# Attention scores as two 64-row products into two PSUM banks, per-tile output copies, and three tiles' softmax shift taken straight from PSUM on VectorE

## The chip, the cores and the metric

The kernel runs on one core of a Trainium2 chip. The metric is the device time of one execution in microseconds (us), as the median of several executions. The engines are named as the profile names them: PE (TensorE, matrix products), PEld (its weight loads), DVE (VectorE), ACT (ScalarE), POOL (GpSimd) and SP (SyncE, which only issues transfers here).

## The reference, cut to what matters

The whole reference is two cross-attention layers and two feed-forward layers with residuals (the first feed-forward is a mixture of experts, the second layer pair works on quantised values). The change touches only the first cross-attention, on 2 x 512 image tokens of 128 values and 2 x 32 text tokens, with 16 heads of 8 values:

```python
q = (x @ Wq + bq).reshape(B, N, NUM_HEADS, HEAD_DIM)      # x is layer-normalised
k = (y @ Wk + bk).reshape(B, M, NUM_HEADS, HEAD_DIM)
v = (y @ Wv + bv).reshape(B, M, NUM_HEADS, HEAD_DIM)
scores = jnp.einsum('bnhd,bmhd->bhnm', q, k) * scale
attn = jax.nn.softmax(scores, axis=-1)
out = jnp.einsum('bhnm,bmhd->bnhd', attn, v).reshape(B, N, IMAGE_DIM)
h = jax.nn.relu(out @ W1 + b1)
return h @ W2 + b2
```

## The kernel before

All work is written out by hand, engine by engine: each engine has its own program, run in the order in which it is written, and engines wait for each other on named semaphores. Nothing reorders work at run time, so what stands behind a waiting instruction waits too.

The 1024 tokens are T = 8 tiles of 128 tokens (tiles 0 to 3 are the first batch entry, 4 to 7 the second). For one tile the attention goes through six steps:

1. **Scores** (PE, L695): the tile's queries `qT` (128 values of all heads by 128 tokens) times `kbd`, a block-diagonal arrangement of the keys (128 by 16 heads x 32 text tokens = 512 columns), into PSUM bank `i % 2`. Then ACT copies the 512 columns into `scores` (a part of the tile `h1T`; L394, semaphore `s_copied`).
2. **Maxima and shift**: DVE takes the 16 maxima of each token (`mx`, L1163), POOL subtracts them (`sd`, L321, semaphore `s_shifted`). Both work on the copy.
3. **Exponentials** (ACT, L427, `ex`).
4. **Transposes** (PE, L709): four 128x128 transposes into bank 2 or 3, copied out by ACT (`exT`, L394).
5. **Outputs** (PE, L719): four products with the values and a column of ones into bank 4 or 5; DVE divides (reciprocal L1178, product L1179, `oN`).
6. **Transposed outputs** (PE, L727): one transpose of `oN` into bank 6 or 7, which hold four tiles each. ACT copies a whole bank (four tiles, 128x512) into `oT` only when its four tiles are done.

PE's loop is a software pipeline. Iteration i does the scores of tile i, the transposes of tile i-2, the outputs of tile i-3 and the transposed outputs of tile i-4, in this order. ACT's iteration i does the copy of scores i, the exponentials of tile i-1 and the copy `exT` of tile i-2. DVE's iteration i does the maxima of tile i and the division of tile i-3; from iteration 4 on it also does other work in between (adding a bias into `xs` at L1167, and scaling weights for a later layer: L1145, L1153, L1187, L1190). Small products that only keep TensorE busy stand in PE's program at several places (`keep_clock`, L648). Behind the loop come the two products of the feed-forward (L737 into banks 0 to 3, L746) and the residual (DVE, L1226), then the rest of the kernel.

An output product of tile t may overwrite its bank once the division of tile t-2 has read it:

```python
if t < 2:
    pe.wait_ge(s["q_ready"], B)
else:
    pe.wait_ge(s["o_ready"], t - 1)
```

Of the kernel before, what the change touches and what calls it, by code (L numbers as in the profile page):

```python
# [12 lines left out]
F32 = mybir.dt.float32  # L13
# [36 lines left out]
TIE_UP = 1.0 + 2.0 ** -22  # L50
X2_DVE = 6
LN1_ACT = (6, 7)
LN1_DVE = tuple(t for t in range(T) if t not in LN1_ACT)
# [35 lines left out]
def build(nc, x, pk_a, pk_c, pk_h, pk_l, pk_f, moe_w1x, moe_w2, out):  # L89
# [7 lines left out]
    with ExitStack() as ctx:  # L97
# [123 lines left out]

        bank = [ctx.enter_context(nc.psum_tensor(f"bank{i}", [P, 512], F32)) for i in range(8)]

        def score_pairs(b):
# [9 lines left out]
        names = ("consts_set tok_ready gates_done kv_psum kbd_ready b2_ready kv_ready bn_done aggr_done var_ready rstd_ready xn_ready xnT_psum xnT_ready "  # L234
                 "q_psum q_ready s_psum s_copied max_ready s_shifted exp_ready exT_psum exT_ready o_psum o_ready oT_psum oT_ready "
                 "ff_hidden_psum ff_hidden_ready ff_psum logits_psum logits_shifted rexp_ready onehot_ready "
                 "route_psum tiles_ready pos_ready slots_abs slot_hot_ready slot1_hot_ready tile_hot_ready row_hot_ready tok_psum idx_ready tilehot_ready texp_ready "
                 "asum_ready wtot_psum thr_ready signs_ready qw_ready "
                 "w4_over w4_abs w4_ready w4T_psum w4T_ready "
                 "xgT_psum xgT_ready h_psum h_ready h_dve_ready y_psum y_ready tok_hot_ready acc_psum x2_ready "  # L240
# [62 lines left out]
        def _(pool):  # L303
# [11 lines left out]

            for i in range(T):
                k = i % 2
                pool.wait_ge(s["max_ready"], i + 1)
# [69 lines left out]
        def _(act):  # L388
# [12 lines left out]
            def normalised(b):  # L401
                act.wait_ge(s["xnT_psum"], b + 1)
                evac(half(xnT, b), bank[2 + b][:]).then_inc(s["xnT_ready"], 1)

            def queries(b):
                act.wait_ge(s["q_psum"], b + 1)
                nc.scalar.activation(half(qT, b), bank[4 + b][:], ACT.Identity, bias=A("bq")).then_inc(s["q_ready"], 1)

            normalised(0)
            queries(0)  # L410
            for i in range(T + 2):
                if i < T:
                    k = i % 2
                    act.wait_ge(s["s_psum"], i + 1)
                    if i >= 2:
                        act.wait_ge(s["s_shifted"], i - 1)
                    evac(scores[:, k].rearrange("p h m -> p (h m)"), bank[k][:]).then_inc(s["s_copied"], 1)
                if i == 1:
                    normalised(1)
                if i == 2:  # L420
                    queries(1)
                if 1 <= i <= T:
                    t = i - 1
                    act.wait_ge(s["s_shifted"], t + 1)
# [197 lines left out]
        def _(pe):  # L622
# [55 lines left out]
            for b in range(B):  # L678
                nc.tensor.matmul(bank[1][:, b * P:(b + 1) * P], A("ctx4", DC)[:, b * P:(b + 1) * P], A("Wv", DC), start=True, stop=False)
                mm = nc.tensor.matmul(bank[1][:, b * P:(b + 1) * P], C("ones", 1), A("bv", 1), start=False, stop=True)  # L680
            mm.then_inc(s["kv_psum"], 1)
            start_clock(2)
            queries(0)
            start_clock(6)
            for i in range(T + 4):
                if i == 2:
                    transpose_half(0, 2, 1)
                if i == 1:
                    pe.wait_ge(s["kv_ready"], 1)
                if i < T:  # L690
                    pe.wait_ge(s["q_ready"], i // HT + 1)
                    pe.wait_ge(s["kbd_ready"], i // HT + 1)
                    if i >= 2:
                        pe.wait_ge(s["s_copied"], i - 1)
                    nc.tensor.matmul(bank[i % 2][:], tok(qT, i), kbd[:, i // HT].rearrange("p h m -> p (h m)"),  # L695
                                     start=True, stop=True).then_inc(s["s_psum"], 1)
                if i == 2:
                    queries(1)
                if i == T + 1:
                    pe.wait_ge(d_h, 16)  # L700
                    pe.wait_ge(s["s_copied"], T)
# [27 lines left out]
            pe.wait_ge(s["s_copied"], T)  # L729
            pe.wait_ge(s["exT_ready"], T)  # L730
# [18 lines left out]

            pe.wait_ge(s["w4_ready"], 1)  # L750
            for c in range(IC):
# [321 lines left out]
        def _(dve):  # L1073
# [62 lines left out]
            for b in range(B):  # L1136
                v.tensor_tensor(vx[:, b, :, 0:HC * DH], bank[1][:, b * P:(b + 1) * P].rearrange("p (c k) -> p c k", c=NC),
                                C("vmask")[:, 0:HC * DH].unsqueeze(1).broadcast_to([P, NC, HC * DH]), ALU.mult)
# [18 lines left out]
            for i in range(T + 3):  # L1157
                if i < T:
                    k = i % 2
                    dve.wait_ge(s["s_copied"], i + 1)  # L1160
                    if i >= 2:
                        dve.wait_ge(s["s_shifted"], i - 1)
                    v.tensor_reduce(mx[:, k, :], scores[:, k], AX, ALU.max).then_inc(s["max_ready"], 1)  # L1163
# [24 lines left out]
                if i == 8:  # L1188
                    dve.wait_ge(s["dve_chain"], w_inverse)
                    v.tensor_tensor(blocks(wv[:]), blocks(pf[:]), spread(winv[:], BLK), ALU.mult).then_inc(s["w4_over"], 1)  # L1190
# [3 lines left out]
            dve.wait_ge(s["w4_over"], 1)  # L1194
            link(v.tensor_tensor(wtr[:], wv[:], wab[:], ALU.add))
# [577 lines left out]
```

## Time and profile before

| | |
|---|---|
| median of 3 runs | 175.83 us (175.6 to 176.51) |
| the profiled execution | 175.58 us, of which 173.8 us are the span that the profile shows |
| PE busy | 161.2 us, 93% of the span |
| DVE busy | 132.3 us, 76% |
| ACT busy | 86.0 us, 49% |
| POOL busy | 65.7 us, 38% |
| the attention loop | about 12.9 to 35.2 us of the span |

The span runs from the first to the last instruction of the profiled execution; the other 1.78 us of its time lie around it. The shares are averages over the whole kernel. What a change of the attention loop can do is read between 12.9 and 41 us: which instruction starts late there, and what released it. A PE product of fp32 values shows as two records ("x2" for one product), since it is carried out in two passes; a transpose is one record. A record of PE ends later than the next one starts, so distances between starts are the price of a PE instruction.

### The profile page before, as it was taken

The numbers are of one execution on the slowest core, as the hardware profiler recorded it, in microseconds if no ns is written. First come the engines' busy times: TensorE is split into PE (matmuls) and PEld (weight loads), VectorE is DVE, ScalarE is ACT, GpSimd is POOL, SyncE is SP. The second block draws the span as 40 slices with busy tenths as digits, with TensorE's granted clock in tenths as the row PEclk, the third lists the DMA queues.
The fourth block names the chain that finished last, engine by engine and source line by source line (L and its number), as shares of the span: only waits on it lengthen the run. The fifth ranks groups of instructions, "written<-read, shape, count | busy, mean of one in ns | idle before, by whom it ended". The sixth has DMA issues, their size and how long they took to land.

```text
span 173.8 us, 3353 instructions
## 1 busy us (share of the span) xinstructions
PE 161.2 (93%) x1051; PEld 111.7 (64%) x1051; DVE 132.3 (76%) x458; ACT 86.0 (49%) x213; POOL 65.7 (38%) x73
## 2 busy tenths in 40 slices
PE   7999999999999989999999888999989988889974
PEld 5764678758665979999999335564325435346753
DVE  0585498897978479977663986753889999999992
ACT  3025876769447234333330183312399455667821
POOL 0224574000300777777760530000000265896830
PEclk9999999999999999999999999999999999999999
DMA  5999800000111876777513000000000000000102
GB/s 180 379 346 334 227 0 2 2 4 0 60 60 18 241 240 189 227 224 200 148 45 124 0 2 0 4 0 0 2 0 0 4 0 0 2 0 0 30 17 77
DMA packets 8658, 14.73 MB, mean 85 GB/s; under 512 B 945, under 2 KB 4145, under 8 KB 8513
## 3 DMA queue, kind: packets, MB, share of 16 engines
q1 hardware_dynamic: 7696, 12.44, 23.2%
q0 software_dynamic: 800, 1.64, 3.3%
q10 hardware_dynamic: 144, 0.43, 0.8%
q8 instruction: 9, 0.15, 0.3%
q14 instruction: 9, 0.07, 0.1%
HBM read 12.15 MB, written 2.36 MB: 84 GB/s over the span
## 4 chain that ended last, share of the span: by engine, by line
PE 45%; DVE 31%; issue 6%; DMA 6%; ACT 6%; POOL 5%; SPq 0%; DVEq 0%; POOLq 0%; ACTq 0%
PE bank L648 6%; PE bank L835 5%; PE bank L719 4%; PE bank L846 4%; POOL y_tokens L340 3%; PE bank L695 3%; PE bank L1030 3%; DVE st L1094 2%; DMA xs<-in_x 2%; DVE hmax L1523 2%; DMA h1T<-y_tokens 2%; PE bank L746 2%; PE bank L737 2%; PE bank L709 2%; DVE xn L1117 2%
## 5 line engine op out<-in xcount | busy, mean ns | idle before, releaser
L648 PE MATMUL bank<-ph 128*128 128x512 f16 x169 | 42.7, 379 | 1.1 <-DVE xs L1426 0.8
L310 POOL TENSOR_TENSOR rs<-ve,mhalf 128x4 f32<-128x4 f32 x8 | 8.4, 1045 | 60.6 <-DVE ve L1101 60.6
L648 PEld LDWEIGHTS bank<-ph 128*128 128x128 f16 x169 | 16.0, 99 | 16.7 <-DVE xs L1426 1.7
L327 POOL DMA_INDIRECT xg<-x_tokens,idx x13 | 13.6, 1045 | 14.1 <-DVE idx L1297 10.4
L846 PE MATMUL bank<-w,hT 128*128 x120 | 16.0, 276 | 0.7 <-ACT hT L502 0.7
L835 PE MATMUL bank<-xgT,w1t 128*128 128x128 f32 x120 | 16.2, 278 | 0.0
L846 PEld LDWEIGHTS bank<-w,hT 128*128 128x128 f32 x120 | 14.6, 192 | 0.9 <-issue 0.9
L835 PEld LDWEIGHTS bank<-xgT,w1t 128*128 128x128 f32 x120 | 14.6, 192 | 0.1
L340 POOL DMA_INDIRECT y_tokens<-xg,tok_of x12 | 12.7, 1060 | 3.7 <-issue 2.7
L394 ACT ACTIVATE xgT<-bank 128x128 f32<-128x128 f32 x15 | 4.2, 277 | 18.9 <-PE bank L827 15.1
L1326 DVE TENSOR_SCALAR hT<-bank,w1t 128x128 f32<-128x128 f32 x30 | 9.1, 344 | 5.6 <-PE bank L835 5.5
L321 POOL TENSOR_TENSOR sd<-h1T,mx 128x512 f32<-128x512 f32 x8 | 9.3, 1169 | 9.2 <-DVE mx L1163 9.2
L1094 DVE BATCH_NORM_STATS2 st<-xs 128x6 f32<-128x128 f32 x32 | 7.2, 281 | 5.2 <-DMA xs<-in_x 5.0
L502 ACT ACTIVATE hT<-bank,w1t 128x128 f32<-128x128 f32 x30 | 9.3, 365 | 1.6 <-PE bank L835 1.6
L1163 DVE TENSOR_REDUCE mx<-h1T 128x16 f32<-128x512 f32 x8 | 5.5, 684 | 5.6 <-ACT h1T L394 5.6
L457 ACT ACTIVATE xn<-xs,negm 128x128 f32<-128x128 f32 x10 | 3.4, 392 | 12.9 <-DVE negm L1111 12.9
L665 PE MATMUL bank<-blank 128*128 128x256 f16 x56 | 8.3, 311 | 1.0 <-POOL blank L305 1.0
L394 ACT ACTIVATE h1T<-bank 128x512 f32<-128x512 f32 (+1 forms) x12 | 6.3, 525 | 4.4 <-PE bank L695 3.4
L695 PE MATMUL bank<-kbd,qT 128*128 128x512 f32 x16 | 8.2, 605 | 0.1
L719 PE MATMUL bank<-vx,exT 128*128 128x36 f32 x64 | 8.1, 274 | 0.0
L665 PEld LDWEIGHTS bank<-blank 128*128 128x128 f16 x56 | 6.1, 113 | 3.0 <-POOL blank L305 1.0
L719 PEld LDWEIGHTS bank<-vx,exT 128*128 128x128 f32 x64 | 7.8, 192 | 0.2
(291 smaller groups left out, 365.3 us busy)
## 6 DMA issues: line engine op xcount, KB each, us to landing
w1t<-in_moe_w1x SPq DMA_DIRECT2D x15, 322.0 KB, 3.8
pl<-in_pk_l SPq DMA_DIRECT2D x1, 1284.5 KB, 8.9
pf<-in_pk_f SPq DMA_DIRECT2D x1, 560.0 KB, 10.1
xs<-in_x SPq DMA_DIRECT2D x2, 256.0 KB, 4.4
y_tokens<-blank SPq DMA_DIRECT2D x1, 512.0 KB, 11.1
x_tokens<-xn SPq DMA_DIRECT2D x2, 256.0 KB, 2.0
h1T<-y_tokens SPq DMA_DIRECT2D x2, 256.0 KB, 3.2
pa<-in_pk_a ACTq DMA_DIRECT2D x1, 420.0 KB, 3.6
```

The costliest lines, as they stand in the source:

```text
L321: nc.gpsimd.tensor_tensor(sd[:, k], scores[:, k], spread(mx[:, k, :], M), ALU.subtract).then_inc(s["s_shifted"], 1)
L327: nc.gpsimd.indirect_dma_start(out=xg[:, t, :], out_offset=None, in_=x_tokens, in_offset=bass.IndirectOffsetOnAxis(ap=idx[:, t:t + 1], axi ...
L340: nc.gpsimd.indirect_dma_start(out=y_tokens, out_offset=bass.IndirectOffsetOnAxis(ap=tok_of[:, t:t + 1], axis=0), in_=xg[:, t, :], in_offs ...
L394: return nc.scalar.activation(dst, src, ACT.Copy)
L502: nc.scalar.activation(hT[:, t % 2, c, :], bank[t % 2][:, c * P:(c + 1) * P], ACT.Relu, bias=w1t[:, t, HID + D + c:HID + D + c + 1]).then_ ...
L648: nc.tensor.matmul(bank[k][:].rearrange("p (a b) -> p a b", b=P), HF("ones"), HF("ones").unsqueeze(1).broadcast_to([P, 4, P]), start=True, ...
L665: nc.tensor.matmul(bank[7][:, 0:2 * D], zeros[:, 0:P], zeros, start=True, stop=True)
L695: nc.tensor.matmul(bank[i % 2][:], tok(qT, i), kbd[:, i // HT].rearrange("p h m -> p (h m)"), start=True, stop=True).then_inc(s["s_psum"], 1)
L719: mm = nc.tensor.matmul(bank[4 + t % 2][:, c * VW:(c + 1) * VW], tok(exT[:, t % 2], c), vx[:, t // HT, c, :], start=True, stop=True)
L835: mm = nc.tensor.matmul(out[:, c * P:(c + 1) * P], w1t[:, t, c * P:(c + 1) * P], xgT[:, t, :], start=True, stop=True)
L846: mm = nc.tensor.matmul(bank[2 + t % 2][:, 0:D], hT[:, t % 2, c, :], w2[:, bass.ds(e, 1), c, :].rearrange("p a d -> p (a d)"), start=(c == ...
L1094: v.bn_stats(st[:, t, :], xs[:, t, :]).then_inc(s["bn_done"], 1)
```

## The change

The scores of a tile become two products of 64 rows each. Heads 0 to 7 live in rows 0 to 63 of `qT` and `kbd`, heads 8 to 15 in rows 64 to 127, and the block-diagonal arrangement is zero elsewhere, so each half needs its own 64 rows and its own 256 columns only. Both halves go to a bank each: banks 0 and 1 for even tiles, 6 and 7 for odd ones. This takes the banks in which the transposed outputs stood, so these now go into free columns of the bank of the outputs (4 or 5), and ACT copies them tile by tile (`head_outputs`, 128x128). An output product must now wait until the transposed output of tile t-2 has been copied (`oT_ready`) and no longer only until it was divided (`o_ready`). For the tiles 1, 3 and 5 (`DIRECT`) ACT does not copy the scores and POOL does not shift them; DVE takes the maxima and subtracts them straight from PSUM. The semaphore `w4_over` becomes a first step of `w4_ready`, and the projected values go through bank 6 in place of 1.

```diff
+DIRECT = (1, 3, 5)
...
+        psum = ctx.enter_context(nc.psum_tensor("psum", [P, 8, 512], F32))
+        bank = [psum[:, i] for i in range(8)]
+        def score_banks(t):
+            return psum[:, 6 * (t % 2):6 * (t % 2) + 2, 0:H * M // 2]
...
+            def head_outputs(t):
+                act.wait_ge(s["oT_psum"], t + 1)
+                evac(oT[:, t * P:(t + 1) * P], bank[4 + t % 2][:, NC * VW:NC * VW + P]).then_inc(s["oT_ready"], 1)
...
             for i in range(T + 2):
-                if i < T:
+                if i < T and i not in DIRECT:
                     k = i % 2
                     act.wait_ge(s["s_psum"], i + 1)
                     if i >= 2:
-                        act.wait_ge(s["s_shifted"], i - 1)
-                    evac(scores[:, k].rearrange("p h m -> p (h m)"), bank[k][:]).then_inc(s["s_copied"], 1)
+                        wait_shifted(i - 2)
+                    evac(scores[:, k].rearrange("p (g h) m -> p g (h m)", g=2), score_banks(i)).then_inc(s["s_copied"], 1)
+                if i >= 5:
+                    head_outputs(i - 5)
...
-            for b in range(B):
-                act.wait_ge(s["oT_psum"], HT * (b + 1))
-                evac(half(oT, b), bank[6 + b][:]).then_inc(s["oT_ready"], 1)
-                if b == 0:
-                    act.wait_ge(s["w4_over"], 1)
+            for t in range(T - 3, T):
+                head_outputs(t)
+                if t == T - 3:
+                    act.wait_ge(s["w4_ready"], 1)
                     nc.scalar.activation(wab[:], wv[:], ACT.Abs, scale=2.0 ** 22).then_inc(s["w4_abs"], 1)
...
-                        pe.wait_ge(s["s_copied"], i - 1)
-                    nc.tensor.matmul(bank[i % 2][:], tok(qT, i), kbd[:, i // HT].rearrange("p h m -> p (h m)"),
-                                     start=True, stop=True).then_inc(s["s_psum"], 1)
+                        wait_scores_read(i - 2)
+                    for g in range(2):
+                        rows, heads = slice(g * P // 2, (g + 1) * P // 2), slice(g * H // 2, (g + 1) * H // 2)
+                        mm = nc.tensor.matmul(score_banks(i)[:, g], tok(qT[rows], i),
+                                              kbd[rows, i // HT, heads].rearrange("p h m -> p (h m)"), start=True, stop=True)
+                    mm.then_inc(s["s_psum"], 1)
...
-                        pe.wait_ge(s["o_ready"], t - 1)
+                        pe.wait_ge(s["oT_ready"], t - 1)
...
-                    nc.tensor.transpose(tok(bank[6 + t // HT], t % HT), oN[:, t, :], ident).then_inc(s["oT_psum"], 1)
+                    nc.tensor.transpose(bank[4 + t % 2][:, NC * VW:NC * VW + P], oN[:, t, :], ident).then_inc(s["oT_psum"], 1)
...
-                pe.wait_ge(s["oT_ready"], b + 1)
+                pe.wait_ge(s["oT_ready"], HT * (b + 1))
...
             for i in range(T + 3):
-                if i < T:
+                if i in DIRECT:
                     k = i % 2
-                    dve.wait_ge(s["s_copied"], i + 1)
+                    dve.wait_ge(s["s_psum"], i + 1)
+                    direct = score_banks(i).rearrange("p g (h m) -> p g h m", m=M)
+                    shares = mx[:, k, :].rearrange("p (g h) -> p g h", g=2)
+                    link(v.tensor_reduce(shares, direct, AX, ALU.max))
                     if i >= 2:
-                        dve.wait_ge(s["s_shifted"], i - 1)
+                        dve.wait_ge(s["exp_ready"], i - 1)
+                    v.tensor_tensor(sd[:, k].rearrange("p (g h) m -> p g h m", g=2), direct,
+                                    shares.unsqueeze(3).broadcast_to([P, 2, H // 2, M]), ALU.subtract).then_inc(s["s_direct"], 1)
+                elif i < T:
```

How the order of instructions moves is seen at two places. The first is PE's iteration 6, before the change: scores of tile 6 into bank 0, transposes of tile 4, outputs of tile 3, transposed output of tile 2.

```order
L695 MATMUL bank0<-kbd,qT 128x512 [waits s_copied,kbd_ready,q_ready]
L709 MATMUL bank2<-pc,ex 128x128 [waits exT_ready,exp_ready]
L709 MATMUL bank2<-pc,ex 128x128 x3
L719 MATMUL bank5<-vx,exT 128x36 [waits o_ready,exT_ready]
L719 MATMUL bank5<-vx,exT 128x36 x3
L727 MATMUL bank6<-pc,oN 128x128 [waits o_ready]
```

The same iteration with the change (all banks are now slices of one tensor `psum`; L723 is the scores, L738 the transposes, L748 the outputs, L756 the transposed output):

```order
L723 MATMUL psum<-kbd,qT 128x256 [waits s_copied,kbd_ready,q_ready]
L723 MATMUL psum<-kbd,qT 128x256
L738 MATMUL psum<-pc,ex 128x128 [waits exT_ready,exp_ready]
L738 MATMUL psum<-pc,ex 128x128 x3
L748 MATMUL psum<-vx,exT 128x36 [waits oT_ready,exT_ready]
L748 MATMUL psum<-vx,exT 128x36 x3
L756 MATMUL psum<-pc,oN 128x128 [waits o_ready]
```

The scores are two instructions of 256 columns, and the outputs wait for a copy of ACT in place of a division of DVE. The second place is ACT's program from the copy of the scores of tile 6 to the last exponentials, before the change:

```order
L394 ACTIVATE h1T<-bank0 128x512 [waits s_shifted,s_psum]
L427 ACTIVATE ex<-sd 128x512 [waits exT_psum,s_shifted]
L394 ACTIVATE exT<-bank2 128x512 [waits o_psum,exT_psum]
L394 ACTIVATE h1T<-bank1 128x512 [waits s_shifted,s_psum]
L427 ACTIVATE ex<-sd 128x512 [waits exT_psum,s_shifted]
L394 ACTIVATE exT<-bank3 128x512 [waits o_psum,exT_psum]
L427 ACTIVATE ex<-sd 128x512 [waits exT_psum,s_shifted]
```

and with it (L401 copies, L447 takes the exponentials; `oT` from `psum` is the new copy of one tile's transposed output):

```order
L401 ACTIVATE h1T<-psum 128x512 [waits s_shifted,s_psum]
L401 ACTIVATE oT<-psum 128x128 [waits oT_psum]
L447 ACTIVATE ex<-sd 128x512 [waits exT_psum,s_direct]
L401 ACTIVATE exT<-psum 128x512 [waits o_psum,exT_psum]
L401 ACTIVATE h1T<-psum 128x512 [waits s_direct,s_psum]
L401 ACTIVATE oT<-psum 128x128 [waits oT_psum]
L447 ACTIVATE ex<-sd 128x512 [waits exT_psum,s_shifted]
L401 ACTIVATE exT<-psum 128x512 [waits o_psum,exT_psum]
L401 ACTIVATE oT<-psum 128x128 [waits oT_psum]
L447 ACTIVATE ex<-sd 128x512 [waits exT_psum,s_shifted]
```

Behind the copy of the scores of tiles 6 and 7 there now stands the copy of the transposed output of tiles 1 and 2, and that of tile 3 stands ahead of the last exponentials.

## Rows read from the trace of the kernel before

**Rows 1.** Busy time by engine, 18 to 30 us: PE, PEld, DVE, ACT, POOL, clock, DMA.

```profile
18.00:30.00 12.00, 11.94 (x81) 9.00 (x79) 8.61 (x20) 9.14 (x18) 6.76 (x6) 1.00 0.24 68
```

**Rows 2.** Chain that ended last: start, us, engine and line.

```profile
25.77 0.44 PE bank L709 x4
26.20 0.82 PE bank L719 x8
```

**Rows 3.** Timeline of PE: start, us, engine line op, then shape and count.

```profile
17.66 1.02 PE L695 MATMUL bank<-kbd,qT 128*128 128x512 f32 x2
...
25.60 0.60 PE L709 MATMUL bank<-pc,ex 128*128 128x128 f32 x4
26.04 0.98 PE L719 MATMUL bank<-vx,exT 128*128 128x36 f32 x8
26.85 0.31 PE L727 MATMUL bank<-pc,oN 128*128 128x128 f32 x1
26.99 1.02 PE L695 MATMUL bank<-kbd,qT 128*128 128x512 f32 x2
27.86 0.60 PE L709 MATMUL bank<-pc,ex 128*128 128x128 f32 x4
...
29.71 1.07 PE L719 MATMUL bank<-vx,exT 128*128 128x36 f32 x8
30.62 0.31 PE L727 MATMUL bank<-pc,oN 128*128 128x128 f32 x1
...
31.21 0.66 PE L709 MATMUL bank<-pc,ex 128*128 128x128 f32 x4
31.71 1.07 PE L719 MATMUL bank<-vx,exT 128*128 128x36 f32 x8
32.61 0.31 PE L727 MATMUL bank<-pc,oN 128*128 128x128 f32 x1
32.76 0.98 PE L719 MATMUL bank<-vx,exT 128*128 128x36 f32 x8
```

**Rows 4.** Timeline of PE where products of 96 rows and of 1 row alternate.

```profile
9.57 0.48 PE L680 MATMUL bank<-pa,pc 1*128 1x128 f32 x2
9.98 0.49 PE L679 MATMUL bank<-pa 96*128 96x128 f32 x2
```

**Rows 5.** Timeline of ACT: copies, exponentials, and one copy of 128x128.

```profile
17.02 0.58 ACT L394 ACTIVATE h1T<-bank 128x512 f32<-128x512 f32 x1
17.50 0.68 ACT L407 ACTIVATE qT<-bank,pa 128x512 f32<-128x512 f32 x1
18.07 0.63 ACT L427 ACTIVATE ex<-sd 128x512 f32<-128x512 f32 x1
...
24.73 0.63 ACT L427 ACTIVATE ex<-sd 128x512 f32<-128x512 f32 x1 [0.59 <-POOL sd L321]
...
25.80 0.60 ACT L394 ACTIVATE h1T<-bank 128x512 f32<-128x512 f32 x1
...
58.00 0.28 ACT L394 ACTIVATE xgT<-bank 128x128 f32<-128x128 f32 x1 [1.25 <-PE bank L819]
```

**Rows 6.** Timeline of DVE.

```profile
22.52 1.27 DVE L1167 SCALAR_TENSOR_TENSOR xs<-pa,tg,xs 128x1024 f32<-128x1024 f32 x1
...
28.68 0.69 DVE L1163 TENSOR_REDUCE mx<-h1T 128x16 f32<-128x512 f32 x1 [0.43 <-ACT h1T L394]
...
29.60 0.29 DVE L1179 TENSOR_TENSOR oN<-bank,rd 128x128 f32<-128x128 f32 x1
...
40.83 0.75 DVE L1226 SCALAR_TENSOR_TENSOR xs<-bank,tg,xs 128x512 f32<-128x512 f32 x1 [0.69 <-PE bank L746]
...
119.58 0.69 DVE L1145 TENSOR_REDUCE amh<-bank 128x1 f32<-128x512 f32 x1 [2.32 <-PE bank L958]
```

**Rows 7.** Timeline of POOL.

```profile
22.68 2.02 POOL L321 TENSOR_TENSOR sd<-h1T,mx 128x512 f32<-128x512 f32 x1 [1.17 <-DVE mx L1163]
...
29.45 1.05 POOL L321 TENSOR_TENSOR sd<-h1T,mx 128x512 f32<-128x512 f32 x1 [1.21 <-DVE mx L1163]
```

More of the change, by code:

```diff
@@ L220, in build @@
         hqT = spare[:, 6 * I4:6 * I4 + 2 * IC * P].rearrange("p (k c n) -> p k c n", k=2, c=IC)
-        bank = [ctx.enter_context(nc.psum_tensor(f"bank{i}", [P, 512], F32)) for i in range(8)]
+        psum = ctx.enter_context(nc.psum_tensor("psum", [P, 8, 512], F32))
+        bank = [psum[:, i] for i in range(8)]
+        def score_banks(t):
+            return psum[:, 6 * (t % 2):6 * (t % 2) + 2, 0:H * M // 2]
         def score_pairs(b):
@@ L234, in build @@
         names = ("consts_set tok_ready gates_done kv_psum kbd_ready b2_ready kv_ready bn_done aggr_done var_ready rstd_ready xn_ready xnT_psum xnT_ready "
[L235 removed]
+                 "q_psum q_ready s_psum s_copied max_ready s_shifted s_direct exp_ready exT_psum exT_ready o_psum o_ready oT_psum oT_ready "
                  "ff_hidden_psum ff_hidden_ready ff_psum logits_psum logits_shifted rexp_ready onehot_ready "
@@ L238, in build @@
                  "asum_ready wtot_psum thr_ready signs_ready qw_ready "
-                 "w4_over w4_abs w4_ready w4T_psum w4T_ready "
+                 "w4_abs w4_ready w4T_psum w4T_ready "
                  "xgT_psum xgT_ready h_psum h_ready h_dve_ready y_psum y_ready tok_hot_ready acc_psum x2_ready "
@@ L314, in _ @@
                 rstd(0, b)
-            for i in range(T):
+            copied = [t for t in range(T) if t not in DIRECT]
+            for n, i in enumerate(copied):
                 k = i % 2
-                pool.wait_ge(s["max_ready"], i + 1)
+                pool.wait_ge(s["max_ready"], n + 1)
                 if i >= 2:
@@ L407, in queries, with wait_shifted @@
                 nc.scalar.activation(half(qT, b), bank[4 + b][:], ACT.Identity, bias=A("bq")).then_inc(s["q_ready"], 1)
+            def wait_shifted(t):
+                if t in DIRECT:
+                    act.wait_ge(s["s_direct"], DIRECT.index(t) + 1)
+                else:
+                    act.wait_ge(s["s_shifted"], t + 1 - len([d for d in DIRECT if d < t]))
             normalised(0)
@@ L423, in _ @@
                     t = i - 1
-                    act.wait_ge(s["s_shifted"], t + 1)
+                    wait_shifted(t)
                     if t >= 2:
@@ L678, in _ @@
             for b in range(B):
-                nc.tensor.matmul(bank[1][:, b * P:(b + 1) * P], A("ctx4", DC)[:, b * P:(b + 1) * P], A("Wv", DC), start=True, stop=False)
-                mm = nc.tensor.matmul(bank[1][:, b * P:(b + 1) * P], C("ones", 1), A("bv", 1), start=False, stop=True)
+                nc.tensor.matmul(bank[6][:, b * P:(b + 1) * P], A("ctx4", DC)[:, b * P:(b + 1) * P], A("Wv", DC), start=True, stop=False)
+                mm = nc.tensor.matmul(bank[6][:, b * P:(b + 1) * P], C("ones", 1), A("bv", 1), start=False, stop=True)
             mm.then_inc(s["kv_psum"], 1)
@@ L684, in _, with wait_scores_read @@
             start_clock(6)
+            def wait_scores_read(t):
+                if t in DIRECT:
+                    pe.wait_ge(s["s_direct"], DIRECT.index(t) + 1)
+                else:
+                    pe.wait_ge(s["s_copied"], t + 1 - len([d for d in DIRECT if d < t]))
             for i in range(T + 4):
@@ L700, in _ @@
                     pe.wait_ge(d_h, 16)
-                    pe.wait_ge(s["s_copied"], T)
+                    wait_scores_read(T - 2)
                     keep_clock(2, 0)
@@ L726, in _ @@
                     pe.wait_ge(s["o_ready"], t + 1)
-                    nc.tensor.transpose(tok(bank[6 + t // HT], t % HT), oN[:, t, :], ident).then_inc(s["oT_psum"], 1)
-            pe.wait_ge(s["s_copied"], T)
+                    nc.tensor.transpose(bank[4 + t % 2][:, NC * VW:NC * VW + P], oN[:, t, :], ident).then_inc(s["oT_psum"], 1)
+            wait_scores_read(T - 1)
             pe.wait_ge(s["exT_ready"], T)
@@ L748, in _ @@
             keep_clock(6, 6)
-            pe.wait_ge(s["w4_ready"], 1)
+            pe.wait_ge(s["w4_ready"], 2)
             for c in range(IC):
@@ L1136, in _ @@
             for b in range(B):
-                v.tensor_tensor(vx[:, b, :, 0:HC * DH], bank[1][:, b * P:(b + 1) * P].rearrange("p (c k) -> p c k", c=NC),
+                v.tensor_tensor(vx[:, b, :, 0:HC * DH], bank[6][:, b * P:(b + 1) * P].rearrange("p (c k) -> p c k", c=NC),
                                 C("vmask")[:, 0:HC * DH].unsqueeze(1).broadcast_to([P, NC, HC * DH]), ALU.mult)
@@ L1157, in _ @@
             for i in range(T + 3):
-                if i < T:
+                if i in DIRECT:
                     k = i % 2
-                    dve.wait_ge(s["s_copied"], i + 1)
+                    dve.wait_ge(s["s_psum"], i + 1)
+                    direct = score_banks(i).rearrange("p g (h m) -> p g h m", m=M)
+                    shares = mx[:, k, :].rearrange("p (g h) -> p g h", g=2)
+                    link(v.tensor_reduce(shares, direct, AX, ALU.max))
                     if i >= 2:
-                        dve.wait_ge(s["s_shifted"], i - 1)
+                        dve.wait_ge(s["exp_ready"], i - 1)
+                    v.tensor_tensor(sd[:, k].rearrange("p (g h) m -> p g h m", g=2), direct,
+                                    shares.unsqueeze(3).broadcast_to([P, 2, H // 2, M]), ALU.subtract).then_inc(s["s_direct"], 1)
+                elif i < T:
+                    k = i % 2
+                    before = len([d for d in DIRECT if d < i])
+                    dve.wait_ge(s["s_copied"], i + 1 - before)
+                    if i - 2 >= 0 and i - 2 not in DIRECT:
+                        dve.wait_ge(s["s_shifted"], i - 1 - len([d for d in DIRECT if d < i - 2]))
                     v.tensor_reduce(mx[:, k, :], scores[:, k], AX, ALU.max).then_inc(s["max_ready"], 1)
@@ L1189, in _ @@
                     dve.wait_ge(s["dve_chain"], w_inverse)
-                    v.tensor_tensor(blocks(wv[:]), blocks(pf[:]), spread(winv[:], BLK), ALU.mult).then_inc(s["w4_over"], 1)
+                    v.tensor_tensor(blocks(wv[:]), blocks(pf[:]), spread(winv[:], BLK), ALU.mult).then_inc(s["w4_ready"], 1)
             dve.wait_ge(s["w4_abs"], 1)
             link(v.tensor_scalar(wab[:], wab[:], 1.25 * 2.0 ** 22, None, ALU.max))
-            dve.wait_ge(s["w4_over"], 1)
+            dve.wait_ge(s["w4_ready"], 1)
             link(v.tensor_tensor(wtr[:], wv[:], wab[:], ALU.add))
```

## The prediction, made blind

> **What bounds the kernel now.** I read the busy times of the attention loop first. From 18 to 30 us PE is busy 11.94 of 12 us, at a granted clock of 1.00 (2.4 GHz, the upper of its two levels), while ACT and DVE reach 9.1 and 8.6 us [rows 1]. The chain of waits agrees: through the loop it runs on PE alone, from transposes to outputs without another engine between [rows 2]. So here whatever lengthens PE's iteration lengthens the kernel.
>
> The timeline of PE then gives the price of each step as the distance between starts: transposes 0.44 (25.60 to 26.04), outputs 0.81, transposed output 0.14, scores 0.87 (26.99 to 27.86), together 2.26 us an iteration [rows 3]. Behind the loop the delay is not absorbed: the residual at L1226 is DVE's first work there that needs the feed-forward, and it waits 0.69 us for PE [rows 6]. DVE's work before it stands behind the last division, which shifts with PE.
>
> **The score step.** Two passes over 512 columns become four over 256. One after another they cost the same 0.87. If the second half, which uses other rows of the array, may run beside the first, the cost falls: with records in program order (both passes of the first half, then both of the second) the second half's first pass can start with the first half's second one, so three passes' time out of four, 0.65. If the halves ran wholly side by side it would be 0.43. No product of before uses rows 64 to 127 alone, so no row decides between these.
>
> What rows do show is the price of changing the number of rows. At 9.57 us a product of 1 row follows one of 96, and at 9.98 the next of 96 follows: 0.41 us for two passes of 128 columns [rows 4]. Two records of that width cost 0.22 elsewhere (four transposes in 0.44 [rows 3]). So about 0.2 us goes with each change. The score step now has two, from 128 rows to 64 and back: 0.4. Whether going from rows 0 to 63 to rows 64 to 127 counts as a third change no row shows; I take none, as the width stays. If it counted, 0.2 more on four tiles would make the sum below 2.7 in place of 1.9. By the Trainium skill (TensorEngine Tiling (Array Packing), Tiling Modes, Key Properties) a change of the tiling mode drains the engine and a change of the tile alone does not: the pair would pay on entry and exit and nothing between, and the sum would stay 1.9.
>
> I take 0.65 + 0.4 = 1.05 us, 0.18 more than before: the rows give the switch, and program order gives the overlap. The ends are 0.43 (wholly side by side, no switch price) and 0.87 + 0.4 = 1.27 (no overlap).
>
> **Tile by tile.** Tiles 0 to 3: the first transposes wait for ACT, whose copy at 17.02, queries at 17.50 and exponentials at 18.07 (done 18.70) follow each other without a gap [rows 5]. The fourth score step starts at 17.66 [rows 3] and would end at 18.71: hidden by that wait, 0. If the step cost 1.27 it would show 0.2; a first tile that ends early could give 0.43.
>
> Tiles 4 and 5: nothing hides them, 2 x 0.18 = 0.36.
>
> **The new wait.** Outputs of tile t now wait for ACT's copy of the transposed output of tile t-2. In iterations 6 and 7 this copy stands in ACT's program right behind the copy of that same iteration's scores. From the end of the score step PE has only the transposes (0.44) to do; ACT starts its copy 0.20 after PE has gone on (25.60 to 25.80 [rows 3, 5]), holds for 0.48 (17.02 to 17.50), and then copies 128x128 in 0.28 (58.00) [rows 5], and I add 0.05 for the signal: 1.01. The exit switch lies under this. The stretch from scores to outputs was 0.87 + 0.44 = 1.31 and becomes 0.2 + 0.65 + 1.01 = 1.86: 0.55 each, 1.1 for the two. Behind the waiting outputs stand the transposed output and the next scores, and so all of ACT and DVE.
>
> In iteration 5 ACT has no score copy (tile 5 is direct), so its small copy is early: 0. In iteration 8 the copy can only follow the transposed output just before: 0.20 + 0.28 + 0.05 = 0.53 against transposes of 0.44, 0.1. In iteration 10 nothing lies between the transposed output of tile 5 and the outputs of tile 7, which followed at 0.15 (32.61, 32.76 [rows 3]): the whole 0.53.
>
> Against this, three small waits at the loop's end vanish in the new ones: 29.71 to 30.62 and 31.71 to 32.61 hold 0.09 more than a plain output step, 31.21 to 31.71 holds 0.06 more than transposes [rows 3]. I take 0.2 off.
>
> **What costs nothing.** The direct tiles take three copies from ACT, three shifts from POOL and give DVE three subtractions of about 0.75 us (nearest: 128x512 from PSUM with a second tensor, 0.75); the maxima cost the same from PSUM (0.69) as from SBUF (0.69) [rows 6]. Cover: DVE waits 0.43 before the maxima of an iteration [rows 6], and PE's own lengthening adds more. Without that cover the division would be late by up to 0.3 per direct tile, and the transposed output behind it. The freed bank is needed two iterations later, over 4 us. A shift on POOL once took 2.02 beside DVE's long addition of SBUF tensors (22.52) and 1.05 beside a division that reads PSUM (29.45, 29.60) [rows 6, 7]; the new subtraction is of the second kind, so I give POOL no loss. The copy of the last transposed outputs is smaller than the old one, but only the second half of the feed-forward needs it, 1.7 us (two 0.87 steps) behind the first: 0. The renamed semaphore and the value bank: 0.
>
> **Sum.** 0.36 + 1.1 + 0.1 + 0.53 - 0.2 = 1.9 us. The profiled execution took 175.58 (span 173.8), which gives 177.5. The median of the runs shown is 0.25 above it, so I forecast 177.7.
>
> **Rivals.** *Wholly side by side, switches paid*: a step of 0.83 in place of 1.05. Four tiles less 0.22 each: +1.0, 176.8. The Trainium skill (TensorE: Matmul & The Clock Gate, Packing small matmuls) describes such halves as starting some 4 ns apart; by it this rival would be the case, as an estimate. Against it speaks the order of the passes: two of the same rows stand together.
>
> *Wholly side by side, switches free* (not slower): the step is 0.43. Then tile 0 gains 0.43, tiles 4 and 5 0.44 each, iterations 6 and 7 lose only 0.43 + 1.01 - 1.31 = 0.13 each, and with 0.1 + 0.53 - 0.2 the plain sum is -0.6: 175.2. Part of it meets a floor: POOL's slow shift of tile 4 ends the exponentials at 25.36 (24.73 + 0.63), 0.24 before the transposes that use them [rows 5, 3]; this turns it to about 0, 175.8. It decides below a step of 0.55 (the plain sum is 5 steps less 2.78). Rows 4 speak against it.
>
> *No overlap at all*, that is, the split does not do what it could: step 1.27, so 0.22 more on tiles 4 to 7 and 0.2 to 0.4 at the entry: +3.0, 178.8. Speaking for it: nothing in this trace shows two products at once.
>
> **How the numbers follow.** Measurements of this kernel tell a change from none at about 0.5%, 0.88 us. Forecast 0.46 (its own range 177.0 to 178.4), no overlap 0.21, side by side with switches 0.13, side by side with free switches 0.15, and 0.05 for a gain that I do not see, such as ACT's freed time reaching PE. Slower: 0.46 + 0.21 and most of the 0.13, 0.78. Same: the free switches and the rest of the 0.13, less a little, 0.16. Faster: 0.06. The range reaches from just under the floor case, 175.7, to no overlap with some late division, 179.2; outside lie the gain that I do not see and part of the free-switch case.
>
> **What would show it.** The four passes of a tile: the second half's first record starting about 0.2 after the first's first one, the transposes starting 1.05 after the first pass; 0.43, 0.83 or 1.27 tell the rivals. Outputs of tiles 3, 4 and 7 with PE idle about 0.5 before them, released by ACT's copy of `oT`; almost none before those of tiles 2 and 6. DVE's subtraction at three times 0.7 to 0.8. The last division 1.9 us later than before, and L1226 later by the same. I am wrong if the outputs wait for something else, if the step costs under 0.6, or if DVE becomes the one that others wait for.

## The result and the profile after

The change makes the kernel slower by 0.9%. Eleven executions had a median of 178.06 us (176.65 to 183.99) against 175.70 us (175.31 to 178.18) for eleven of the kernel before. In four of the eleven the granted clock was below full for a while; without these the ratio is 1.0088 (95% interval 1.0057 to 1.0119), some 1.5 us. The profile that came with this timing is one of the four, so the attention stage is read below from the same kernel run again (177.07 us, 176.77 to 177.63; ratio 1.0082, 1.0051 to 1.0113), whose profiled execution took 176.92 us with a span of 175.0.

Busy times from 18 to 30 us come first, in the columns of [rows 1].

```profile
18.00:30.00 12.00, 10.88 (x85) 8.64 (x84) 9.23 (x19) 8.29 (x19) 4.89 (x4) 1.00 0.25 69
```

PE was busy 11.94 of these 12 us and now is 10.88: it waits. The timeline of PE shows where. Scores are now L723, transposes L738, outputs L748, transposed output L756, feed-forward L766.

```profile
18.32 0.66 PE L738 MATMUL psum<-pc,ex 128*128 128x128 f32 x4 [0.29 <-ACT ex L447]
...
22.62 0.66 PE L738 MATMUL psum<-pc,ex 128*128 128x128 f32 x4
23.12 0.98 PE L748 MATMUL psum<-vx,exT 128*128 128x36 f32 x8
...
24.17 0.70 PE L723 MATMUL psum<-kbd,qT 64*128 64x256 f32 x4
24.80 0.66 PE L738 MATMUL psum<-pc,ex 128*128 128x128 f32 x4
25.92 1.05 PE L748 MATMUL psum<-vx,exT 128*128 128x36 f32 x8 [0.46 <-ACT oT L401]
26.81 0.31 PE L756 MATMUL psum<-pc,oN 128*128 128x128 f32 x1
27.05 0.70 PE L723 MATMUL psum<-kbd,qT 64*128 64x256 f32 x4
27.68 0.66 PE L738 MATMUL psum<-pc,ex 128*128 128x128 f32 x4
28.70 1.05 PE L748 MATMUL psum<-vx,exT 128*128 128x36 f32 x8 [0.37 <-ACT oT L401]
...
29.73 0.60 PE L738 MATMUL psum<-pc,ex 128*128 128x128 f32 x4
...
33.06 0.31 PE L756 MATMUL psum<-pc,oN 128*128 128x128 f32 x1
33.83 1.05 PE L748 MATMUL psum<-vx,exT 128*128 128x36 f32 x8 [0.46 <-ACT oT L401]
...
36.37 3.60 PE L766 MATMUL psum<-oT,pa 128*128 128x512 f32 x8
```

Three starts of the kernel before answer to the second transposes, the scores of tile 6 and the feed-forward:

```profile
18.75 0.66 PE L709 MATMUL bank<-pc,ex 128*128 128x128 f32 x4
...
24.74 1.02 PE L695 MATMUL bank<-kbd,qT 128*128 128x512 f32 x2
...
35.23 1.02 PE L737 MATMUL bank<-oT,pa 128*128 128x512 f32 x2
```

PE is ahead by 0.43 us at the second transposes and by 0.57 at the scores of tile 6, behind by 0.06 at those of tile 7 (26.99 in [rows 3]), and behind by 1.14 at the feed-forward. The three waits for ACT's copy `oT`, before the outputs of tiles 3, 4 and 7, eat the lead and more. The chain that ended last no longer runs on PE alone:

```profile
21.96 2.03 POOL sd L328
...
25.03 0.58 ACT h1T L401
25.61 0.18 ACT oT L401
25.79 0.14 issue
25.92 1.05 PE psum L748 x8
```

On DVE the direct subtraction takes 0.69, and the residual is later by 1.15 us than in [rows 6] (40.83), still waiting the same 0.69 for PE:

```profile
15.53 0.69 DVE L1195 TENSOR_TENSOR sd<-psum,mx 128x512 f32<-128x512 f32 x1
...
41.98 0.75 DVE L1266 SCALAR_TENSOR_TENSOR xs<-psum,tg,xs 128x512 f32<-128x512 f32 x1 [0.69 <-PE psum L775]
```

The delay is not absorbed later either: the residual behind the expert stage starts at 97.85 in place of 96.58, 1.27 later.

**What I had not foreseen: the clock.** In three of the eleven executions the mean granted clock was 0.96, and they took 183.2 to 184.0 us. Stretches of the first profile of the changed kernel (181.4 us span; the columns are those of [rows 1], so the clock stands third from the end):

```profile
26.00:28.00 2.00, 2.00 (x16) 1.55 (x17) 1.66 (x4) 0.99 (x3) 1.05 (x1) 1.00 0.02 4
28.00:30.00 2.00, 1.63 (x10) 1.42 (x8) 0.69 (x1) 1.51 (x4) 0.87 (x1) 0.66 0.00 0
30.00:35.00 5.00, 5.00 (x24) 4.46 (x24) 3.07 (x8) 1.67 (x4) 0.18 (x1) 0.50 0.00 0
...
45.00:50.00 5.00, 5.00 (x38) 4.11 (x38) 3.09 (x16) 4.63 (x15) 0.00 (x0) 1.00 0.00 0
```

Its PE is level with the other execution up to the outputs of tile 4, which come right after the second wait:

```profile
28.65 1.89 PE L748 MATMUL psum<-vx,exT 128*128 128x36 f32 x8 [0.37 <-ACT oT L401]
```

The same eight records took 1.05 at 28.70 above. The clock went from 1.00 to 0.50, that is from 2.4 to 1.2 GHz, right behind the two waits, and was back at 1.00 by 45 us. None of the 62 executions of the kernel before that were timed beside it took more than 178.7 us or had a mean clock below 0.98.

### The profile page after: what moved, and what is told of

It reads as the page before. It is cut to its first block, busy times and chain, and to the rows that moved or that the text cites. A ratio compares the mean times of both kernels' runs of the same rounds, so it can differ in the third digit from the quotient of the medians.

```text
span 181.4 us, 3383 instructions
## 1 busy us (share of the span) xinstructions
PE 166.6 (92%) x1067; PEld 117.0 (65%) x1067; DVE 134.3 (74%) x461; ACT 85.2 (47%) x216; POOL 62.1 (34%) x70
## 4 chain that ended last, share of the span: by engine, by line
PE 46%; DVE 30%; ACT 6%; issue 6%; DMA 5%; POOL 5%; ACTq 0%; DVEq 0%; POOLq 0%
PE psum L667 7%; PE psum L864 5%; PE psum L875 5%; PE psum L748 5%; POOL y_tokens L347 2%; PE psum L1059 2%; DVE st L1123 2%; DMA xs<-in_x 2%; DVE hmax L1563 2%; PE psum L775 2%; PE psum L766 2%; DVE xn L1146 2%; POOL sd L328 2%; PE psum L848 2%; DMA h1T<-y_tokens 2%
## 5 line engine op out<-in xcount | busy, mean ns | idle before, releaser
L667 PE MATMUL psum<-ph 128*128 128x512 f16 x169 | 44.6, 392 | 1.4 <-DVE xs L1466 1.0
L667 PEld LDWEIGHTS psum<-ph 128*128 128x128 f16 x169 | 16.4, 102 | 17.6 <-DVE xs L1466 2.0
L875 PE MATMUL psum<-w,hT 128*128 x120 | 16.0, 277 | 0.7 <-DVE hT L1366 0.7
L864 PE MATMUL psum<-xgT,w1t 128*128 128x128 f32 x120 | 16.2, 279 | 0.0
L875 PEld LDWEIGHTS psum<-w,hT 128*128 128x128 f32 x120 | 14.6, 192 | 1.0 <-issue 0.9
L864 PEld LDWEIGHTS psum<-xgT,w1t 128*128 128x128 f32 x120 | 14.6, 192 | 0.1
L1366 DVE TENSOR_SCALAR hT<-psum,w1t 128x128 f32<-128x128 f32 x30 | 9.1, 345 | 5.9 <-PE psum L864 5.7
L401 ACT ACTIVATE xgT<-psum 128x128 f32<-128x128 f32 x15 | 4.2, 277 | 19.1 <-PE psum L856 16.4
L748 PE MATMUL psum<-vx,exT 128*128 128x36 f32 x64 | 11.4, 337 | 1.3 <-ACT oT L401 1.3
L748 PEld LDWEIGHTS psum<-vx,exT 128*128 128x128 f32 x64 | 11.1, 261 | 2.0 <-issue 2.0
L521 ACT ACTIVATE hT<-psum,w1t 128x128 f32<-128x128 f32 x30 | 9.3, 365 | 1.6 <-PE psum L864 1.6
```

Source lines behind the costliest of these rows:

```text
L521: nc.scalar.activation(hT[:, t % 2, c, :], bank[t % 2][:, c * P:(c + 1) * P], ACT.Relu, bias=w1t[:, t, HID + D + c:HID + D + c + 1]).then_ ...
L667: nc.tensor.matmul(bank[k][:].rearrange("p (a b) -> p a b", b=P), HF("ones"), HF("ones").unsqueeze(1).broadcast_to([P, 4, P]), start=True, ...
L864: mm = nc.tensor.matmul(out[:, c * P:(c + 1) * P], w1t[:, t, c * P:(c + 1) * P], xgT[:, t, :], start=True, stop=True)
L875: mm = nc.tensor.matmul(bank[2 + t % 2][:, 0:D], hT[:, t % 2, c, :], w2[:, bass.ds(e, 1), c, :].rearrange("p a d -> p (a d)"), start=(c == ...
```

## The experiments

All ratios are to the kernel before on the same chip; "the change" is the kernel above.

**The change again.** No edit.

> The change itself once more, for a profile in which the clock stays at 1.00. Theory A (the new waits of the outputs for ACT's copy of the transposed output cost the time): PE idle 0.5 to 0.6 us before the outputs of tiles 3 and 4 and about 0.5 before those of tile 7, 1.6 in all, the score step at 0.74 (0.64 from its first pass to the transposes, 0.1 ahead of it) against 0.87 before; 177.2 us. Theory B (the split itself costs it, by its switches between 64 and 128 rows): the same time, with the score step at 1.05 or more and smaller waits.

Measured 177.07 us, shown above. All six executions had a clock of 0.999 or 1.00, so the loss of 0.8% exists without any fall of the clock. That fits the first of the two theories: the waits are there, and the score step is no longer than before.

**Scores whole again.** The split alone is undone, so the scores of a tile are one product into one bank again; everything else of the change stays.

```diff
-return psum[:, 6 * (t % 2):6 * (t % 2) + 2, 0:H * M // 2]
+return psum[:, 6 * (t % 2)].rearrange("p (g n) -> p g n", g=2)
...
-for g in range(2):
-    rows, heads = slice(g * P // 2, (g + 1) * P // 2), slice(g * H // 2, (g + 1) * H // 2)
-    mm = nc.tensor.matmul(score_banks(i)[:, g], tok(qT[rows], i),
-                          kbd[rows, i // HT, heads].rearrange("p h m -> p (h m)"), start=True, stop=True)
+mm = nc.tensor.matmul(psum[:, 6 * (i % 2)], tok(qT, i), kbd[:, i // HT].rearrange("p h m -> p (h m)"),
+                      start=True, stop=True)
```

> The split alone is undone: one product of 128 rows and 512 columns into one bank, all else as in the change. Theory A: the score step goes back to 0.87, the first tile is 0.4 later, tiles 4 and 5 0.13 each; the waits stay; about 0.8 us slower than the change, 178.0. Theory B: faster than the change by the switches, 175.7 to 176.2.

Measured 178.03 us (177.49 to 178.59), ratio 1.0131 (1.0099 to 1.0163). Timeline of PE:

```profile
18.70 0.65 PE L736 MATMUL psum<-pc,ex 128*128 128x128 f32 x4
...
22.44 1.02 PE L721 MATMUL psum<-kbd,qT 128*128 128x512 f32 x2
23.30 0.60 PE L736 MATMUL psum<-pc,ex 128*128 128x128 f32 x4
...
26.66 1.05 PE L746 MATMUL psum<-vx,exT 128*128 128x36 f32 x8 [0.51 <-ACT oT L401]
```

The step is 0.86 again, and the waits stay. The feed-forward starts at 37.33, 0.96 behind the change. So the split is worth about 1 us and is not what makes the change slow; I had costed it as a loss.

**Both halves on the same rows.** Each half reads rows 0 to 63, so the two products need the same rows of the array; their number, size and banks stay. The scores of heads 8 to 15 are left out by this (they come out as zero).

```diff
-rows, heads = slice(g * P // 2, (g + 1) * P // 2), slice(g * H // 2, (g + 1) * H // 2)
+rows, heads = slice(0, P // 2), slice(g * H // 2, (g + 1) * H // 2)
```

> Both halves of the scores read rows 0 to 63 (so the scores of heads 8 to 15 come out as zero and the computation of these heads is left out); number, size and banks of the products stay. Theory A (the score step is short because two halves on different rows go through the array at once): the distance from a tile's first score pass to the transposes grows from 0.64 to 1.05 or 1.1, on the first tile and tiles 4 to 7: about 2.1 us over the change, 179.2. Rival (products of 64 rows are short by themselves): 177.1, as the change.

Measured 179.94 us (179.38 to 187.21, four executions, one of them at a mean clock of 0.954), ratio 1.0215 (1.0159 to 1.0271). Timeline of PE:

```profile
23.47 1.13 PE L723 MATMUL psum<-kbd,qT 64*128 64x256 f32 x4
24.52 0.66 PE L738 MATMUL psum<-pc,ex 128*128 128x128 f32 x4
```

The step is 1.05, as against 0.63 of the same form in the change. The four passes of one tile grouped by line (shortest, median, longest ns; then first and last start), on the same rows:

```profile
L723 PE MATMUL psum<-kbd,qT x4: 376/376/480, 23.5 to 24.2; 64*128 64x256 f32 x4
```

and in the change:

```profile
L723 PE MATMUL psum<-kbd,qT x4: 376/428/480, 24.2 to 24.5; 64*128 64x256 f32 x4
```

On the same rows the starts are spread over 0.7 us, in the change over 0.3. A narrow window of the timeline shows the passes of one tile two by two; these rows are of the first profile of the changed kernel, while its clock was still at 1.00:

```profile
24.11 0.49 PE L723 MATMUL psum<-kbd,qT 64*128 64x256 f32 x2
...
24.43 0.38 PE L723 MATMUL psum<-kbd,qT 64*128 64x256 f32 x2
24.75 0.33 PE L738 MATMUL psum<-pc,ex 128*128 128x128 f32 x1
```

The four passes go as two pairs, 0.32 apart. A pair lasts 0.49 and its longest pass 0.48, so the two starts of a pair are at most 0.01 apart. Two passes on the same rows do not do that, so a pair is one pass of each half: different rows let the halves run side by side. That the measured 1.05 equals my forecast for the change is a coincidence: it is two halves one after the other plus 0.18, and not 0.65 + 0.4.

**The small copy first.** ACT does the copy of the transposed output ahead of the copy of the scores.

```diff
 for i in range(T + 2):
+    if i >= 5:
+        head_outputs(i - 5)
     if i < T and i not in DIRECT:
         ...
-    if i >= 5:
-        head_outputs(i - 5)
```

> The order in ACT's program alone is changed: in each iteration the copy of the transposed output stands ahead of the copy of the scores. Theory A: the waits before the outputs of tiles 3 and 4 are gone, that of tile 7 stays: 0.8 to 1.1 us faster than the change, 176.1 to 176.4, and the granted clock stays at 1.00 throughout. Theory B: no more than 0.2 faster than the change.

Measured 176.43 us (175.28 to 178.09, twelve executions), ratio 1.0034 (1.0011 to 1.0057). Timeline of PE:

```profile
25.46 1.05 PE L748 MATMUL psum<-vx,exT 128*128 128x36 f32 x8
...
32.88 1.05 PE L748 MATMUL psum<-vx,exT 128*128 128x36 f32 x8 [0.46 <-ACT oT L401]
...
35.42 3.60 PE L766 MATMUL psum<-oT,pa 128*128 128x512 f32 x8
```

The waits of tiles 3 and 4 are gone but for 0.2 at tile 3 (0.64 from its transposes to its outputs, 24.82 to 25.46), that of tile 7 stays, and the feed-forward starts 0.95 earlier than in the change. That shows that the order on ACT, with the 512-column copy ahead of the 128-column one, makes these two waits.

**Late tiles apart as well.** The same, and the transposed outputs of tiles 4 and 5 go into banks 6 and 7, whose scores have been read by then, so that outputs 6 and 7 wait for the division only.

```diff
+def transposed(t):
+    return bank[6 + t % 2][:, 0:P] if t in (4, 5) else bank[4 + t % 2][:, NC * VW:NC * VW + P]
...
-pe.wait_ge(s["oT_ready"], t - 1)
+pe.wait_ge(s["oT_ready" if t < 6 else "o_ready"], t - 1)
...
+if t == 4:
+    wait_scores_read(T - 1)
```

> On top of the copy standing first, the transposed outputs of tiles 4 and 5 go into banks 6 and 7, which no scores need any more, so the outputs of tiles 6 and 7 wait for a division again and not for a copy. Theory A: the wait of 0.46 before the outputs of tile 7 goes, and with it 0.6 us: 175.6 to 175.9, no different from before. Rival (the wait only uncovers another, DVE's division or the exponentials): 176.3.

Measured 175.38 us (175.18 to 176.11), ratio 0.9976 (0.9937 to 1.0016). Timeline of PE:

```profile
32.18 0.98 PE L752 MATMUL psum<-vx,exT 128*128 128x36 f32 x8
...
34.65 3.60 PE L772 MATMUL psum<-oT,pa 128*128 128x512 f32 x8
```

The third wait is gone too, and the feed-forward starts 0.58 earlier than in the kernel before. Without its waits the change gains in its stage. A second timing:

> The version with the small copy ahead of the score copy and the late transposed outputs in banks 6 and 7, once more with more runs. By its stage (feed-forward 0.58 us earlier than before) 0.4 to 0.8 us under before, a ratio of about 0.997; rival: the landing of the expert stage's last scatter hides it, 0.999 to 1.002.

Measured 176.00 us (175.05 to 176.95, twelve executions), ratio 0.9990 (0.9959 to 1.0020): no change that can be told in the whole, although the residual starts at 40.07 here.

**No direct tiles.** The small copy first, with all eight tiles copied by ACT and shifted by POOL.

```diff
-DIRECT = (1, 3, 5)
+DIRECT = ()
```

> On top of the copy standing first, no tile is direct: all eight take ACT's copy and POOL's shift. If the direct tiles are worth little by themselves, since PE sets the pace: 176.3 to 176.8. If ACT's freed time is what keeps the new copies off PE's way: over 177.

Measured 178.24 us (176.79 to 178.70), ratio 1.0109 (1.006 to 1.0158). Timeline of PE:

```profile
35.43 3.60 PE L766 MATMUL psum<-oT,pa 128*128 128x512 f32 x8
```

The feed-forward starts 0.01 from where it does with direct tiles, and the residual too (41.03 and 41.02). So, with the small copy first, they are worth nothing in this stage. The time itself missed the 176.3 to 176.8 that was expected for that case. The median is 1.8 us longer than with them, in another timing. That arises behind 41 us: the profile has a longer landing of the last scatter (4.12 against 3.73) and a fall of the clock near 101 us (one of its 40 slices at 0.7). Four of the six executions took 178.2 to 178.7 and two 176.8, two of the four at a full clock. Whether the difference hangs on the direct tiles stays open.

**Filled waits.** Two small products that only keep PE busy stand in each wait of tiles 3 and 4 of the change. PE first waits for the transfer that brings their operand (`d_h`).

```diff
+if i == 6:
+    pe.wait_ge(d_h, 16)
...
+if t in (3, 4):
+    keep_clock(2, 2 + t % 2)
 pe.wait_ge(s["oT_ready"], t - 1)
```

> Two products that only keep TensorE busy (0.43 us together) are put into each of the two waits ahead of the outputs of tiles 3 and 4; they write a bank that is free there. Theory A, with the idle stretches as what precedes the fall of the clock: the granted clock stays at 1.00 in every run, and the time is that of the change in its undisturbed runs, 177.2 (0 to 0.2 more). Rival: the clock falls in part of the runs all the same, as the score steps of 64 rows are still there.

Measured 177.09 us (176.70 to 177.56), ratio 1.0079 (1.0050 to 1.0109), clock 0.998 to 1.00 in all six. The change on the same chip fell in none of its six either, so this told nothing about the clock.

**Longer waits, empty and filled.** The first kernel lengthens the two waits by a 512-column copy on ACT that nobody reads; the second adds four small products on PE in each of them, with the same wait for `d_h` (all that stands behind the first dots in the edit).

```diff
+if i in (6, 7):
+    evac(junk[:, 0:512], pa[:, 0:512])
 if i >= 5:
     head_outputs(i - 5)
...
+if i == 6:
+    pe.wait_ge(d_h, 16)
...
+if t in (3, 4):
+    keep_clock(4, 2 + t % 2)
```

> The changed kernel with one more 512-column copy on ACT, whose output nobody reads, ahead of the oT copy in iterations 6 and 7, so that PE's idle time before the outputs of tiles 3 and 4 grows from about 0.4 to about 1.0 us each. Theory (the granted clock falls in some executions because of these idle times): the stage is about 1.0 to 1.2 us longer (about 178.2), and more executions than with the change alone show a mean clock near 0.95 and some 6 us more. Rival (the falls do not hang on these idle times): 178.2 and no more such executions than before.

> The same with four small products on PE (about 0.86 us) inside each of these two waits, so that the wait is as long but PE is hardly idle in it. Theory (idle time brings the clock down): the same feed-forward start within 0.2 us as with the longer wait alone, about 178.2, and a mean clock of 0.99 to 1.00 in every execution. Rival: executions at 0.95 are as frequent as with the longer wait alone.

The empty ones: 185.58 us (184.09 to 187.33), ratio 1.0514 (1.0450 to 1.0578), mean clock 0.945 to 0.954 in all six. The filled ones: 178.37 us (177.87 to 178.48), ratio 1.0120 (1.0074 to 1.0167), 0.998 to 1.00 in all six. Timeline of PE with the empty waits:

```profile
26.45 1.05 PE L750 MATMUL psum<-vx,exT 128*128 128x36 f32 x8 [0.98 <-ACT oT L401]
...
29.75 1.89 PE L750 MATMUL psum<-vx,exT 128*128 128x36 f32 x8 [0.89 <-ACT oT L401]
```

and its stretches:

```profile
28.00:30.00 2.00, 1.11 (x10) 0.70 (x6) 0.81 (x2) 1.68 (x4) 0.28 (x1) 0.91 0.00 0
30.00:35.00 5.00, 5.00 (x24) 4.66 (x25) 1.97 (x8) 2.28 (x6) 0.77 (x1) 0.50 0.00 0
```

Timeline of PE with the filled waits:

```profile
28.73 1.03 PE L669 MATMUL psum<-ph 128*128 128x512 f16 x4
29.68 1.08 PE L754 MATMUL psum<-vx,exT 128*128 128x36 f32 x8
```

and its stretches:

```profile
28.00:30.00 2.00, 2.00 (x15) 1.10 (x11) 0.83 (x2) 1.65 (x4) 0.26 (x1) 1.00 0.00 0
30.00:35.00 5.00, 4.52 (x38) 3.95 (x37) 3.68 (x10) 3.38 (x9) 0.79 (x1) 1.00 0.02 5
```

The outputs of tile 4 start at the same time (29.75 and 29.68), but take 1.89 against 1.08, and the clock is 0.50 against 1.00 afterwards. PE's idle time in these waits, not the delay, brings the clock down: six of six against none of six. With the change's own waits, half as long, it happened in 3 of 17 executions, in one of four of the kernel on the same rows (its two waits were 0.36 each), and in none of six with whole scores (0.51 each).

**No filler before the feed-forward.** The version with late tiles apart, without the three small products of `keep_clock(3, 2)` (0.65 us) just ahead of the feed-forward.

```diff
-keep_clock(3, 2)
```

> On top of the late tiles apart, the three products that only keep TensorE busy ahead of the feed-forward (0.65 us on PE's way) are taken out. DVE's work behind the last division has 0.69 us to spare, so all of it should come back: 175.0 to 175.2, faster than before by 0.3%. Rival: DVE's scaling of weights, or the clock, takes it back: 175.6 or more.

Measured 176.53 us (174.24 to 177.61), ratio 0.9996 (0.9936 to 1.0057), with the residual 1.22 earlier than before (39.61). The gain of the stage did not show in the total, against the 175.0 to 175.2 that was expected. A second timing:

> That version without the five products that only keep PE busy ahead of the feed-forward, once more with more runs. By its stage (the residual 1.22 us earlier than before) 0.9 to 1.3 us under before, a ratio of about 0.993; rival: later waits hide it, as in its first run, 0.999 to 1.001.

Measured 174.71 us (174.17 to 176.56, twelve executions), ratio 0.9945 (0.9910 to 0.9980). DVE no longer waits for PE at the residual:

```profile
39.78 0.75 DVE L1271 SCALAR_TENSOR_TENSOR xs<-psum,tg,xs 128x512 f32<-128x512 f32 x1
```

It is the fastest version measured, by 0.55% in one timing and by nothing that can be told in the other. How much of this the kernel before would gain by dropping the same products was not tried.

## Why the prediction was right or wrong

The direction and the cause of the loss were right, and 177.7 us lies between the two medians at full clock (177.84 for seven executions of the first timing, 177.07 for six of the second). But the sum of 1.9 us came out at 1.14 in its stage, and one step of it failed, the overlap of the two halves. That the total lies so near is in part luck: what came on top behind 41 us (1.45 in the medians of the second timing) is in no term of mine.

**The score step: wrong in its overlap.** I took 0.65 + 0.4 = 1.05, 0.18 more than before. In the change it is 0.63 from the first pass to the transposes (24.17 to 24.80), the first pass starts 0.24 after the transposed output (26.81 to 27.05) where it was 0.14 [rows 3], and the transposes behind it take 0.50 (22.62 to 23.12) where they took 0.44. Together 0.79, 0.08 less than 0.87. Program order does not hold the second half back: the passes go in pairs, and the step was 1.05 on the same rows and 0.63 on different ones, a difference of 0.42, about half of 0.87. So the overlap is whole, 0.43 and not 0.65. The rest, 0.79 - 0.43 = 0.36, is the price of the two changes of the number of rows, where I had 0.4: 0.10 ahead of the first pair, 0.10 between the pairs (0.32, where 256 columns take 0.22), 0.10 from the last pair to the transposes, and 0.06 in the transposes. Nothing is paid between the halves. That is the rival "wholly side by side, switches paid" (0.83, +1.0), to which I had given 13%. Rows 4 were a fair guide to the switches, but my argument on the overlap had no row under it. The Trainium skill (TensorE: Matmul & The Clock Gate, Packing small matmuls) has such halves start some 4 ns apart; the trace agrees, with the two starts of a pair at most 0.01 us apart.

**Tiles 0 to 3: wrong.** I took 0, as if the wait for ACT stood still. The transposes of tile 1 start 0.43 earlier (18.75 to 18.32), the gain that I had named for a first tile that ends early. The wait moves with that tile: the copy of its scores starts at 13.58 in place of 14.01, and its exponentials at 16.05 in place of 16.48. With the scores whole the transposes of tile 1 start at 18.70, and with the split but no direct tiles at 18.33, so the gain belongs to the split.

**Tiles 4 and 5: wrong with the step.** Forecast +0.36; from the transposes of tile 1 to the scores of tile 6 the change gains 0.57 - 0.43 = 0.14.

**The new waits: right in place and cause, a little short in size.** Outputs of tiles 3, 4 and 7 wait for ACT's copy `oT`, and those of tile 2 do not. Iteration 6 lost 0.57 + 0.06 = 0.63 and iteration 7 lost 0.42 (27.05 to 29.73, against 26.99 to 29.25); I had 0.55 each. In iteration 6 it was 1.12 from the transposes to the outputs (24.80 to 25.92), where I had 1.01: the signal that I had put at 0.05 was the 0.14 of "issue" in the chain. From there to the feed-forward the loss was 6.64 - 5.98 = 0.66 (29.73 to 36.37, 29.25 to 35.23), where I had 0.1 + 0.53 - 0.2 = 0.43. The small waits did vanish as forecast, all but 0.01. What I had short were the wait of iteration 8 (0.17, where I had 0.1), that of tile 7 (0.77 from the transposed output to the outputs in place of 0.15: 0.62, where I had 0.53) and 0.08 in the outputs of tile 7 themselves.

**The direct tiles: right in the stage.** The subtraction took 0.69 (forecast 0.75), and the feed-forward did not move without them. POOL's slow shift stayed at 2.02 (2.03 as a piece of the chain).

**Behind the stage: not absorbed, as forecast.** The 1.14 at the feed-forward was 1.15 at the residual, 1.27 behind the expert stage and 1.45 in the medians (177.07 and 175.62). Where the last 0.2 arose was not traced.

So -0.43 - 0.14 + 0.63 + 0.42 + 0.66 = 1.14. An error of 0.93 up to the scores of tile 6 (forecast +0.36, measured -0.57) met one of 0.18 the other way in the waits (1.53 and 1.71). The clock was not in the prediction at all: I counted a wait at its length, and in 3 of 17 executions it cost some 6 us more.

## What to carry to other kernels

Two products on disjoint rows can overlap whole although they stand one behind the other in the program; price the change of the number of rows (0.36 us for both ways here) and then measure. When a buffer is merged with another, look at what stands ahead of the copy that frees it on its engine: moving one small copy ahead of a large one gave back 0.95 of 1.14 us in the stage here. An idle stretch that a change puts into a busy PE is not worth its length alone: look at the granted clock behind it, in several executions.

## What the runs showed of the hardware that was not expected

**The clock behind short waits.** Two waits of 0.46 and 0.37 us, 2.8 us apart, after a busy loop, were followed by a fall in 3 of 17 executions; two of 0.98 and 0.89 in 6 of 6; with four small products in them in 0 of 6. The 0.50 right behind the waits is seen in one profile of each kind; in the other executions the fall is known by their mean clock (0.96, and 0.945 to 0.954). The single wait of 0.46 before the outputs of tile 7, which the filled kernel kept, was followed by no fall.

**The last scatter of the expert stage lands after 2.3 to 4.1 us,** by one profile of each kernel. It is on the chain that ended last, and the spread is larger than what this change does in its stage. In the kernel before:

```profile
89.28 2.26 DMA y_tokens<-xg,tok_of
...
91.93 3.72 DMA h1T<-y_tokens
```

and in the version without filler, second timing:

```profile
88.23 3.77 DMA y_tokens<-xg,tok_of
...
92.02 2.81 DMA h1T<-y_tokens
```

There the scatter starts 1.05 us earlier and its readers end 0.8 us earlier (94.83 against 95.65). What sets the landing was not tried. It is why the stage was read beside each total, and why gains of under 1 us were clear at 40 us and unclear at the end.
